# Causal masks cut to the scores' 32x64 tiles, the natural unit's masks issued ahead of one wait, pair order turned round

**Trace summary.** The page is one execution under the profiler, slowest core; times in us unless marked ns, Lnnn a source line. Parts: engine busy times, 40 slices in busy tenths (PEclk is TensorE's granted clock), DMA queues, the critical chain, the costliest instruction groups (busy, mean ns, idle before and its releaser), DMA issues.

```text
span 2746.4 us, 102780 instructions
## 1 busy us (share of the span) xinstructions
PE 2549.8 (93%) x43138; PEld 1762.6 (64%) x43138; DVE 1809.3 (66%) x3986; ACT 1635.4 (60%) x3364; POOL 1269.3 (46%) x944
## 2 busy tenths in 40 slices
PE   5999999989999999988999999989989999999899
PEld 3666666655565555555666666668856666666677
DVE  6777777753555555535777777757767777777576
ACT  1555555553445445445877778763367787777633
POOL 5544555440000000005766777643367776677444
PEclk9999999997999999999999999999999999999999
DMA  1001100100221111101111111113311111111143
GB/s 38 22 25 27 27 26 23 27 24 22 59 64 45 35 32 36 33 23 30 40 35 40 39 38 40 35 36 89 89 32 40 37 40 35 40 40 37 45 116 107
DMA packets 233946, 114.49 MB, mean 42 GB/s; under 512 B 90768, under 2 KB 223952, under 8 KB 233488
## 3 DMA queue, kind: packets, MB, share of 16 engines
q1 hardware_dynamic: 214544, 98.73, 13.9%
q10 hardware_dynamic: 18944, 9.20, 1.2%
HBM read 60.41 MB, written 29.36 MB: 33 GB/s over the span
## 4 chain that ended last, share of the span: by engine, by line
PE 78%; DMA 8%; ACT 7%; issue 4%; DVE 2%; SPq 1%; POOL 1%; DVEq 0%; POOLq 0%; ACTq 0%
PE nat L734 12%; DMA hs<-h_d 7%; PE bank L807 6%; PE nat L1053 5%; ACT wpT L1367 5%; PE nat L1039 5%; PE t_ps L1079 5%; PE nat L727 4%; PE bank L1079 4%; PE nat L1067 4%; PE nat L1030 4%; PE bank L884 3%; PE nat L1061 3%; PE bank L927 3%; PE t_ps L1103 2%
## 5 line engine op out<-in xcount | busy, mean ns | idle before, releaser
L1224 ACT ACTIVATE pT<-t_ps 128x1024 f32<-128x1024 f32 (+3 forms) x512 | 360.5, 704 | 515.5 <-PE t_ps L741 515.5
L1533 DVE TENSOR_REDUCE negmax<-nat 128x4 f32<-128x1024 f32 (+3 forms) x512 | 418.5, 823 | 317.6 <-PE nat L734 314.3
L626 POOL TENSOR_TENSOR rot<-rot 128x512 f32<-128x512 f32 x256 | 323.9, 1276 | 318.4 <-DVE rot L1751 311.6
L741 PE MATMUL t_ps<-qT,kT 32*64 32x256 f32 (+3 forms) x8448 | 433.4, 312 | 1.9 <-issue 1.8
L734 PE MATMUL nat<-kT,qT 32*64 32x256 f32 (+3 forms) x8448 | 432.9, 312 | 1.8 <-issue 1.7
L1361 ACT ACTIVATE wprobs<-nat,wbias,q_rn 128x128 f32<-128x128 f32 x1024 | 371.9, 476 | 4.7 <-DVE wbias L1778 4.7
L553 POOL TENSOR_TENSOR rstd<-vare,neg_half 128x2 f32<-128x2 f32 x63 | 44.3, 702 | 618.0 <-DVE vare L1583 618.0
L734 PEld LDWEIGHTS nat<-kT,qT 32*64 32x64 f32 x8448 | 258.0, 133 | 63.3 <-issue 7.0
L741 PEld LDWEIGHTS t_ps<-qT,kT 32*64 32x64 f32 x8448 | 258.0, 133 | 4.8 <-issue 4.4
L1773 DVE TENSOR_REDUCE wnegmax<-nat 128x8 f32<-128x1024 f32 x128 | 155.9, 1218 | 117.7 <-PE nat L1030 117.7
L727 PE MATMUL nat<-tri,ident_bf 64*64 64x128 bf16 x2112 | 161.9, 226 | 68.7 <-issue 48.3
(11 more groups left out here) (165 smaller groups left out, 5707.3 us busy)
## 6 DMA issues: line engine op xcount, KB each, us to landing
wv<-wv SPq DMA_DIRECT2D x128, 130.0 KB, 2.4
hx<-h_d SPq DMA_DIRECT2D x96, 128.0 KB, 2.8
x_d<-res SPq DMA_DIRECT2D x64, 128.0 KB, 1.9
h_d<-hy SPq DMA_DIRECT2D x64, 128.0 KB, 1.9
hs<-h_d SPq DMA_DIRECT2D x96, 64.0 KB
xt<-in_x SPq DMA_DIRECT2D x32, 128.0 KB, 2.2
qT<-negmax_T SPq DMA_DIRECT2D x256, 4.0 KB
xr<-in_x SPq DMA_DIRECT2D x32, 128.0 KB, 2.1
```

The costliest lines, as they stand in the source:

```text
L626: tt(rot[:, t, a], rot[:, t, a], rot2[:, t, a], ALU.add).then_inc(S(f"c_rs{t}{a}"), 1)
L741: return mm(key_bank(r)[QC * j:QC * j + QC, qs * k:qs * k + qs], kT[W * r:W * r + W, n % QDEPTH, g if layer_of(n) == 0 else 0, QC * jc:QC ...
L1224: nc.scalar.activation(pT[:, n % 2, p0:p0 + 4 * qs].rearrange("p (r s) -> p r s", r=2), key_ps[:, :, 0:2 * qs], ACT.Exp).then_inc(S("e"), 1)
L1533: v.tensor_reduce(negmax[:, 2 * rp:2 * rp + 2, :, c], query_ps[:, 2 * rp:2 * rp + 2, 0:2 * keys].rearrange("p r (k s) -> p r k s", k=2), a ...
```

**Timings so far.**

| what | before |
|---|---|
| median of 3 runs | 2742.17 us (2734.26 to 2753.33) |
| profiled execution | 2748.24 us, span 2746.4 us |
| TensorE matmul busy | 2549.8 us, 93% |
| weight load busy | 1762.6 us, 64% |
| VectorE / ScalarE / GpSimd busy | 66% / 60% / 46% |
| chain that ended last | PE 78%, DMA 8%, ACT 7%, issue 4% |
| masks (L727) | 4224 matmuls, the first at 46.4 us, the last at 1239.7 us |

**Reference program.**

```python
def _L0_attn_ref(x, Wqkv, bqkv, W1p, W2p, plucker_scale, Wout, bout):
    ...
    std_logits = jnp.einsum('bhid,bhjd->bhij', q, k) * dh ** (-0.5)
    ...
    logits = std_logits + plucker_bias * plucker_scale[None, :, None, None]
    causal = jnp.triu(jnp.ones((T, T), bool), 1)
    logits = jnp.where(causal[None, None], -jnp.inf, logits)
    attn = jax.nn.softmax(logits, axis=-1)
    out = jnp.einsum('bhij,bhjd->bhid', attn, v)
    ...
x = L0_attn_x
xn = _layernorm(x, axis=-1)
x = x + _L0_attn_ref(xn, ...) + _L0_ffn_ref(xn, ...)
xn = _layernorm(x, axis=-1)
x = x + _L1_attn_ref(xn, ...) + _L1_ffn_ref(xn, ...)   # _L1_attn_ref: causal too; _L1_ffn_ref: two windowed layers
```

**Patch.** The masks are cut in two along the 64 rows that they contract over. Before, one mask matmul multiplies a 64x64 part of the identity with a 64x128 mask, on a 64x64 tile of the array. After, two matmuls (`a` = 0, 1) of 32 rows each, on the tile that the scores of the same head use, accumulate to the same block; `sel` holds the two 32-row selections. Mask matmuls per call go from 8 to 16. The natural unit's masks are issued ahead of the waits for the transposed slot, with one more `carry` (a semaphore increment by TensorE's queue) between. In each pair of products the transposed one comes first. The setup on VectorE builds `tri` and `sel` in other pieces.

```diff
@@ -124,7 +124,9 @@
         ident = sb("ident", [P, P])
         ident_bf = sb("ident_bf", [P, P], BF16)
         tri_T = sb("tri_T", [P, W])
-        tri = sb("tri", [P, 2, 2, QC], BF16)
+        tri = sb("tri", [P, 2, 2, 2, QC], BF16)
+        sel_f = sb("sel_f", [P, W])
+        sel = sb("sel", [P, 2, QC], BF16)
         one_row = sb("one_row", [P, 1])
         neg_half = sb("neg_half", [P, 64])
 
@@ -721,12 +723,13 @@
             base = layer * NB
             tr = nc.tensor.transpose
 
-            def mask(tile, columns, which, r, j):
-
-                rows = slice(QC * (r // 2), QC * (r // 2) + QC)
-                mm(tile[QC * j:QC * j + QC, columns[0]:columns[1]].rearrange("p (k s) -> p k s", k=2)[:, :, columns[2]:columns[2] + QC],
-                   ident_bf[rows, rows], tri[rows, which], start=True, stop=False, skip_group_check=True,
-                   tile_position=(QC * (r // 2), QC * j))
+            def mask(tile, columns, which, r, j, a):
+
+
+                rows = slice(W * r, W * r + W)
+                to = tile[QC * j:QC * j + QC, columns[0]:columns[1]].rearrange("p (k s) -> p k s", k=2)[:, :, columns[2]:columns[2] + QC]
+                mm(to, sel[rows, a], tri[rows, which, a], start=(a == 0), stop=False, skip_group_check=True,
+                   tile_position=(W * r, QC * j))
 
             def query_scores(u, n, r, j, k):
 
@@ -762,6 +765,13 @@
                     pe.wait_ge(S("max"), 8 * 2 * NB)
                 if not has_keys and seen(8 * n + u):
                     pe.wait_ge(S("beside"), 8 * n + u)
+                (c, rp), (jc, kp) = query_unit(u), key_unit(u)
+                keys, qs = QC * (c + 1), key_chunk(jc)[0]
+                carry(pe)
+                for a in range(2):
+                    for r in range(2):
+                        for j in range(2):
+                            mask(query_bank(2 * rp + r), (0, 2 * keys, QC * c), 0, 2 * rp + r, j, a)
                 if has_keys:
                     if 8 * old + u == 0:
                         pe.wait_ge(S("beside"), 8 * LAG)
@@ -769,18 +779,16 @@
                         pe.wait_ge(S("neg"), 64 * (old + 1))
                     if seen(8 * old + u - KEY_AHEAD):
                         pe.wait_ge(S("e"), 8 * old + u - KEY_AHEAD)
-                (c, rp), (jc, kp) = query_unit(u), key_unit(u)
-                keys, qs = QC * (c + 1), key_chunk(jc)[0]
                 carry(pe)
-                for r in range(2):
-                    for j in range(2):
-                        mask(query_bank(2 * rp + r), (0, 2 * keys, QC * c), 0, 2 * rp + r, j)
-                        mask(key_bank(2 * kp + r), (0, 2 * qs, 0), 1, 2 * kp + r, j)
+                for a in range(2):
+                    for r in range(2):
+                        for j in range(2):
+                            mask(key_bank(2 * kp + r), (0, 2 * qs, 0), 1, 2 * kp + r, j, a)
                 for k in range(2):
                     for r in range(2):
                         for j in range(2):
+                            last_k = key_scores(u, old, 2 * kp + r, j, k)
                             last_q = query_scores(u, new, 2 * rp + r, j, k)
-                            last_k = key_scores(u, old, 2 * kp + r, j, k)
                 if not has_keys:
                     last_q.then_inc(S("nat"), 1)
                     last_k.then_inc(S("beside"), 1)
@@ -1506,13 +1514,16 @@
                 v.transpose(tri_T[:], mask_f[:]).then_inc(S("masks"), 1)
                 v.tensor_tensor(j_coef[:], j_coef[:], j_sign[:], ALU.mult)
                 v.tensor_reduce(one_row[:], ident[:, ONE:P:W], axis=AX, op=ALU.add)
+                v.tensor_reduce(sel_f[:], ident[:].rearrange("p (b w) -> p w b", w=W), axis=AX, op=ALU.add).then_inc(S("sel_dve"), 1)
                 dve.wait_ge(S("masks"), 1)
-                for b in range(R):
-                    rows, half, other = slice(W * b, W * b + W), b % 2, 1 - b % 2
-                    for which, part in enumerate((mask_f, tri_T)):
-                        v.memset(tri[rows, which, :, W * other:W * other + W], -1e30 if half == which else 0.0)
-                        v.tensor_copy(tri[rows, which, :, W * half:W * half + W],
-                                      part[rows].unsqueeze(1).broadcast_to([W, 2, W]))
+                for which, part in enumerate((mask_f, tri_T)):
+                    for a in range(2):
+                        v.memset(tri[:, which, a, :, W * (1 - a):W * (1 - a) + W], -1e30 if a == which else 0.0)
+                        v.tensor_copy(tri[:, which, a, :, W * a:W * a + W], part[:].unsqueeze(1).broadcast_to([P, 2, W]))
+                dve.wait_ge(S("sel_dve"), 1)
+                for a in range(2):
+                    v.memset(sel[:, a, W * (1 - a):W * (1 - a) + W], 0.0)
+                    v.tensor_copy(sel[:, a, W * a:W * a + W], sel_f[:])
                 v.tensor_scalar(wq_up[:], wq_up[:], DH ** -0.5, None, ALU.mult)
                 v.tensor_tensor(bias1[:], bias1[:], bias0[:], ALU.add).then_inc(S("bias_dve"), 1)
                 v.tensor_copy(b_vrow[:], b_vcol[:].broadcast_to([P, P])).then_inc(S("setup_dve"), 1)
```

**Estimate beforehand.** TensorE was taken to bound the causal stage; masks to first score fall from 0.23 to about 0.17 us in each call, 528 x 0.06 = 32 us less, giving 2711 us, range 2685 to 2748 us.

**After the run.** New time over old: 1.0159, so slower.

| | before | after |
|---|---|---|
| median | 2738.22 us (2733.4 to 2753.33, 4 runs) | 2785.28 us (2783.47 to 2789.2, 4 runs) |
| ratio | | 1.0159, 95% interval 1.0131 to 1.0186 |
| profiled span | 2746.4 us | 2781.6 us |
| masks, first to last | 46.5 to 1239.7 us | 45.6 to 1283.0 us |

The change made the kernel 1.6% slower. All of it lies in the causal stage, which takes 44 us longer; what follows it takes 1498.7 us instead of 1506.7.

A forecast was written before the change was run, and what follows sets the result against it.

The forecast's parts named there:

- the price of the added instructions: In each call's mask phase: eight more load and matmul pairs, 16 masks at 8 ns, at least 0.13 us, perhaps 0.17.
- TensorE bounds the causal stage, and its time per call counts nearly in full: Causal stage: TensorE is busy 93% of the span, so its time in each of 528 calls counts nearly in full.
- The change of tile shape from 64x64 to 32x64: Between a call's last mask and first score: about 0.09 us of the 0.14 us gap is the shape change, and is removed.
- The rival that I named: Gap behind masks is the in-order queue and stays; added pairs and semaphore step cost 32 us, 2774 us; over 1% slower: 0.10.
- Early masks, pair order, setup: Natural masks now and then overlap the wait for the transposed slot; VectorE setup and turned pair order are worth under 1 us.

**Why the prediction was wrong.**

I predicted 2711 us and a faster kernel, by cutting the time from a call's first mask to its first score from 0.23 to 0.17 us. It came out at 2785.28 us, 1.6% slower. The step that failed is the price of the added instructions: fetching them was put at nothing, and TensorE stood still for it 85 us longer than before.

**Main cause, shown.** The change adds eight pairs of weight load and matmul to each of 528 calls, and TensorE's straight-line program is fetched in blocks of 256 instructions that then don't come fast enough. The engine stood still at 98 block ends for 92.7 us of the causal stage (the two causal attentions, which run first and hold the masks), against 11 and 7.6 us before. Of 100 blocks whose last instruction started under 2.0 us after the fetch, 88 ended in a stop; of the 99 that took over 2.5 us, none. Without the second half of each mask (the count goes back to that of before but for 464 semaphore steps, and the mask values are zero) the changed kernel took 2702.99 us; with the halves put back one column wide it took 2793.19 us. So the extra instructions cost some 80 to 90 us, and nearly all of it by being instructions, not by the columns that they stream. Not all of that is fetching: of 82.9 us in the causal stage, with the halves against without, 39.4 are stops. The rest is the starting time of the instructions themselves, 0.066 us a call where the clock was full, and a part that isn't resolved, in which the lower granted clock (0.98 in the stage against 0.99) may have a share.

**TensorE bounds the causal stage, and its time per call counts nearly in full: right.** The stage grew by 44.2 us (1193.2 to 1237.4). Stops grew by 85.1 us; the rest shrank by 41, where I had forecast 32 less. In the first 224 of the 528 calls after the pipeline has filled, with the clock full nearly throughout, the time grew by 28.6 us and the stops by 42.3, so the rest shrank by 13.7 us, 0.06 us each, as forecast. So without the stops the predicted saving is there.

**The change of tile shape from 64x64 to 32x64 costs about 0.09 us in a call and goes away: right.** The median from first mask to first score fell from 0.236 to 0.136 us, 0.10 where I had booked 0.06; with 32x64 masks issued where they were before and in the old order it was 0.135, so it is the shape. The mean did not fall (0.24 to 0.26 us), as waits and stops now fall between the two as well. With the masks on the scores' tiles and nearly the old count, the kernel took 2702.99 us, 1.5% less than before, in spite of 53 us of stops. The Trainium skill (TensorEngine Tiling (Array Packing), Key Properties) says that changing the tiling mode drains the engine; the fall by 0.10 us agrees.

**The price of the added instructions: the step that failed.** I priced eight pairs by the 8 ns at which matmuls start in a burst and put the mask phase at 0.17 us; supplying them had no term in the sum. Inside a call the price holds. But over a few calls a second limit holds that no group's row shows: where the engine had caught up with the fetch, the next block's first instruction came 2.4 to 2.5 us (median) after the packet had started and never under 2.17, and in dense stretches the engine gets through the rest of its block in less. The row on queue q8, kind "instruction", 344 packets and 5.64 MB over the span, stood on the page before; TensorE's instructions divided by it give the block size. And the burst behind the 8 ns itself ran into such a stop in the kernel before: 30 of its 32 matmuls had started by 603.51 us, and the last two started at 604.00, with no engine waited for.

**The rival that I named** (the gap behind the masks stays, eight pairs and a semaphore step come on top, 2774 us) is nearest in time, by luck, and wrong in mechanism: the gap went, and the early masks with their semaphore step and the turned pair order, tried on the kernel before, took 2746.65 us, ratio 1.0003.

**Early masks, pair order, setup: worth nothing, nearly as said.** The first two together gave the ratio 1.0003 just named; I had given the early masks an occasional gain. Of the setup, the first mask starts at 45.6 instead of 46.5 us.

**How much is paid depends on alignment.** With 32x64 masks issued behind both waits the count is the same but for one step per call, and the kernel took 2749.82 us. The loop is then 1022 instructions instead of 1029, its block ends drift by two instructions per iteration in place of five and stay in a good place through most of the first part of the stage (the part in which the first attention's batches enter): 8 stops of 7.6 us against 49 of 42.3 us, and that part takes 501.8 instead of 536.2 us; the second part takes the same (682.8 and 683.7). Moving the changed kernel's stream by 80 instructions, with no other change, swapped its good and bad stretches (the first part took 516.0 us instead of 536.2, the second 693.3 instead of 683.7); as a whole it gave 2779.03 us, which is not clear of the 2785.28 us. What is left open: why one place in the loop is good and another bad was not worked out instruction by instruction, why a fetch starts when it does, and why the changed kernel was granted less clock in the second part.

**What to carry to other kernels.**

Where an engine runs straight-line code at a high rate, count its instructions as a cost of their own: divide the packets of kind "instruction" into them, and look for gaps put down to "issue" in the middle of a burst. A change that makes single instructions cheaper but doubles them can lose by the fetch what it wins on the array. And with such code some per cent of a stretch can hang on how the loop's length falls on the block size (501.8 against 536.2 us here, for nearly the same instructions), so a variant should be compared in more than one alignment before its idea is judged.

**What the runs showed of the hardware.**

- TensorE's instructions come in packets of 16384 bytes, 256 instructions each, one such packet taking about 1.0 us (median, before, causal stage). In the causal stage of the changed kernel 255 of 257 blocks have just one fetch start within them, at the 121st instruction (median; the 81st to 177th in the middle 80%), so a dense second half of a block is what makes the engine stop. In the kernel before it started at the 86th (median). What sets this place isn't shown.
- In the changed kernel a stopped engine resumed 2.2 to 3.0 us after the start of a fetch's packet, 2.46 us in the median.
- Instructions that stream next to nothing still cost: 8 more pairs of load and one-column matmul in each of 528 calls took the kernel from 2702.99 to 2793.19 us.
- In the first part of the stage an iteration's time goes with the place of the block ends in it: iterations of 1029 instructions with the first block end at 127 down to 117 took 17.3 to 17.6 us wherever in the run they came (from 151 us on with the stream moved by 80 instructions, from 314 us with 40, from 473 us unmoved); at 182 down to 172 they took 20.0 to 21.2 us (moved by 40, and unmoved).
- By the trace, matmuls on different row tiles need not start in program order: natural scores started at 602.51 us, and some of the transposed masks issued ahead of them at 602.53 us and later. So the turned order within a pair says little about which product starts first.
